# A fused decoder layer on one core: the score masks written by ScalarE, statistics operands padded to 128 partitions, loads moved forward, a new order of work, and identity products on TensorE in three batches

## The diff under test

ScalarE copies the mask into psA ahead of nearly all A scores (all but the first of batch 0 and those of batch 15), and TensorE adds its two matmuls to it. The statistics operands of the two gates have 128 partitions with zeros instead of 16 and 8. Constants and the first batch's key pack, keys, hidden states, v and short filter result are loaded in phase b, into buffers of their own. The output gate takes a tanh instead of an exponential and a reciprocal. Several users of the bank ps_e move to ps_join. The stacks of key and query parts are loaded in two halves. The order of the operations is new: the grams of a batch lie at the end of stage 0 instead of the start of stage 1. In batches 0 to 2, TensorE multiplies an identity (bf16, 128x256 columns, into psO, read by nobody) a listed number of times ahead of 16 operations, 140 times a batch.

```diff
@@ phase_b, SyncE: loads for phase cx behind those of the filter @@
+                if group == EARLY_AT:
+                    sp.dma_start(temp[:, 0:1], bass.AP(dram["logit_temp"].tensor, 0, [[0, P], [1, 1]])).then_inc(early["const_loaded"], 16)
+                    sp.dma_start(static[:, 0], bass.AP(dram["conv_res_logit"].tensor, 0, [[0, P], [1, H]])).then_inc(early["const_loaded"], 16)
+                    sp.dma_start(early["causal"][:], dram["level_masks"][:, LEVELS + 2]).then_inc(early["const_loaded"], 16)
+                elif group == EARLY_AT + 2:
+                    sp.dma_start(early["keypack0"][:], dram["keypack"][0]).then_inc(early["pack_loaded"], 16)
+                elif group == EARLY_AT + 4:
+                    sp.dma_start(early["k_tok"][:, 0], dram["k_tok"][0]).then_inc(early["pack_loaded"], 16)
+                    sp.dma_start(early["hT0"][:], dram["hT"][0]).then_inc(early["hT_loaded"], 16)
+                elif group == EARLY_AT + 6:
+                    sp.dma_start(keep["shared"][:, 0, 0], dram["v_tok"][0]).then_inc(early["vs_loaded"], 16)
+                    sp.dma_start(keep["shared"][:, 0, 1], dram["short_tok"][0]).then_inc(early["vs_loaded"], 16)
...
@@ constants of phase cx @@
+WARM_TURNS = 3
+WARM = {"gram0": 20, "p2": 12, "a0": 8, "b0": 4, "c0": 4, "state": 4, "rhs1": 4, "a1": 4, "b1": 4, "c1": 4, "out": 4, "tT": 48, "gate1": 4,
+        "oT8": 8, "og1": 4, "og2": 4}
...
-C_ORDER = [(0, "ld_pack"), (6, "eB11"), (3, "oge"), (6, "sB12"), (1, "gram0"), (6, "eB12"), (6, "sB13"), (6, "eB13"),
...
+C_ORDER = [(0, "tt"), (3, "og2"), (3, "oge"), (1, "rv"), (4, "kA1"), (3, "ogs"), (3, "ctxT"), (2, "tT"), (2, "tTc"), (3, "cTc"),
+           (1, "sums0a"), (1, "sq0"), (7, "rstdb"), (1, "p2"), (1, "xur"), (4, "sA1"), (4, "mA1"), (4, "ld_K1"), (4, "kA2"),
+           (1, "sums1a"), (1, "sq1"), (7, "st_x2"), (2, "gate1"), (2, "gelu1"), (4, "sA2"), (4, "mA2"), (4, "kA3"), (6, "tu0"),
...
+           (1, "sums2"), (5, "sB12"), (5, "eB12"), (0, "gram0"), (0, "nat0"), (4, "sA13"), (4, "mA13"), (5, "sB13"),
+           (5, "eB13"), (0, "att0"), (5, "pv2"), (4, "kA14"), (5, "sB14"), (5, "eB14"), (4, "sA14"), (2, "ostat"), (2, "st8"),
+           (2, "oT8"), (4, "mA14"), (2, "oT8c"), (4, "kA15"), (0, "gram1"), (0, "nat1"), (0, "ld_vs"), (6, "statb"),
...
-        wg1_stats = sb("wg1_stats", [16, D])
+        wg1_stats = sb("wg1_stats", [P, D])
...
-        wog1_stats = sb("wog1_stats", [8, P])
+        wog1_stats = sb("wog1_stats", [P, P])
...
-        statsT = sb("statsT", [16, TT, P])
+        statsT = sb("statsT", [P, TT, P])
...
-        ogT = sb("ogT", [8, TT, P])
+        ogT = sb("ogT", [P, TT, P])
...
+        def masked_by_act(b, k):
+
+            return b < B - 1 and b + k > 0
...
+        ident_half = ident[:].bitcast(BF16)
...
@@ phase_cx, SyncE @@
-            sp.dma_start(temp[:, 0:1], bass.AP(dram["logit_temp"].tensor, 0, [[0, P], [1, 1]])).then_inc(const_loaded, 16)
-            sp.dma_start(static[:, 0], bass.AP(dram["conv_res_logit"].tensor, 0, [[0, P], [1, H]])).then_inc(const_loaded, 16)
-            sp.dma_start(causal[:], dram["level_masks"][:, LEVELS + 2]).then_inc(const_loaded, 16)
-            part("ld_pack", 0)
-            part("ld_vs", 0)
-            part("ld_hT", 0)
+            sp.dma_start(long[0][:], dram["long_tok"][:, :, 0]).then_inc(vs_loaded[0], 16)
+            sp.wait_ge(S_zero, 2)
...
@@ phase_cx, TensorE @@
-            pe.wait_ge(S_zero, 1)
+            pe.wait_ge(S_zero, 3)
+
+            def keep_warm(n):
+
+                for _ in range(n):
+                    nc.tensor.matmul(psO[:, 0], ident_half[:, 0:P], ident_half, start=True, stop=True, skip_group_check=True)
 
             def part(op, b):
                 par = b % 2
+                if b < WARM_TURNS:
+                    keep_warm(WARM.get(op, 0))
...
-                    if k == 0:
-                        pe.wait_ge(stack_loaded[slot], STACK_LOADS * uses(b))
+                    if k % HP == 0:
+                        pe.wait_ge(stack_loaded[slot][k // HP], STACK_LOADS * uses(b))
...
-                    if b + k > 0:
-                        pe.wait_ge(maxed, HEAD_STEPS * b + k - two)
-                    nc.tensor.matmul(bank.rearrange("p t q -> p (t q)"), ident_bf[:],
-                                     mask_q[:, t].rearrange("p s k -> p (s k)"), start=True, stop=False, skip_group_check=True)
+                    if masked_by_act(b, k):
+                        pe.wait_ge(mask_written, HEAD_STEPS * b + k)
+                    else:
+                        if b + k > 0:
+                            pe.wait_ge(maxed, HEAD_STEPS * b + k - two)
+                        nc.tensor.matmul(bank.rearrange("p t q -> p (t q)"), ident_bf[:],
+                                         mask_q[:, t].rearrange("p s k -> p (s k)"), start=True, stop=False, skip_group_check=True)
...
@@ phase_cx, ScalarE @@
+                elif op[:2] == "kA":
+                    k = int(op[2:])
+                    if masked_by_act(b, k):
+                        if b == 0 and k == 1:
+                            act.wait_ge(prep_step, 6)
+                        act.wait_ge(maxed, HEAD_STEPS * b + k)
+                        nc.scalar.activation(psA[:].rearrange("p t q -> p (t q)"), mask_q[:, k % 2].rearrange("p s k -> p (s k)"),
+                                             ACT.Copy).then_inc(mask_written, 1)
...
-                    nc.scalar.activation(og[:, 0], ps_e[:, 256:258], ACT.Exp, bias=bog2[:, 1:2], scale=-1.0).then_inc(og_exp, 1)
+                    nc.scalar.activation(og[:, 0], ps_e[:, 256:258], ACT.Tanh, bias=bog2[:, 1:2], scale=0.5).then_inc(og_exp, 1)
...
```

More of the change, by code:

```diff
@@ L570, with phase_b @@
 DEPTH = 4
+EARLY_AT = 4
 FIR_COLS = P + HB
-def phase_b(nc, sems, dram, keep, used):
+def phase_b(nc, sems, dram, keep, used, early):
     with ExitStack() as ctx:
@@ L598, in phase_b @@
         CHAIN_STEPS = 2 * (CH - 2)
+        temp, static, const_step, act_const = (early[n] for n in ("temp", "static", "const_step", "act_const"))
         block = ctx.enter_context(nc.Block())
@@ L624, in _ @@
             store(1)
+            sp.wait_ge(early["const_loaded"], 48)
+            sp.wait_ge(early["pack_loaded"], 32)
+            sp.wait_ge(early["hT_loaded"], 16)
+            sp.wait_ge(early["vs_loaded"], 32)
             sp.wait_ge(long_stored, 32)
@@ L648, in _ @@
                 nc.scalar.activation(out, psum[n][:].rearrange("p c t b -> p (t b) c"), ACT.Copy).then_inc(kept, 1)
+                if group == EARLY_AT + 2:
+                    act.wait_ge(early["const_loaded"], 48)
+                    act.wait_ge(const_step, 1)
+                    nc.scalar.activation(temp[:, 2:3], temp[:, 1:2], ACT.Exp, scale=-1.0).then_inc(act_const, 1)
+                    nc.scalar.activation(static[:, 1], static[:, 0], ACT.Exp, scale=-1.0).then_inc(act_const, 1)
+                elif group == EARLY_AT + 6:
+                    act.wait_ge(const_step, 2)
+                    nc.scalar.activation(temp[:, 4:5], temp[:, 3:4], ACT.Ln).then_inc(act_const, 1)
         @block.gpsimd
@@ L685, in _ @@
                 nc.vector.tensor_tensor(below1, below1, out1, ALU.add).then_inc(chain_single, 1)
+                if j == 5:
+                    dve.wait_ge(early["const_loaded"], 48)
+                    nc.vector.scalar_tensor_tensor(temp[:, 1:2], temp[:, 0:1], -1.0, temp[:, 0:1], ALU.mult, ALU.max).then_inc(const_step, 1)
+                elif j == 12:
+                    dve.wait_ge(act_const, 2)
+                    nc.vector.tensor_scalar(temp[:, 3:4], temp[:, 2:3], 1.0, None, ALU.add).then_inc(const_step, 1)
+                    nc.vector.tensor_scalar(static[:, 2], static[:, 1], 1.0, None, ALU.add).then_inc(const_step, 1)
+                elif j == 20:
+                    dve.wait_ge(const_step, 3)
+                    nc.vector.reciprocal(static[:, 0], static[:, 2]).then_inc(const_step, 1)
+                    dve.wait_ge(act_const, 3)
+                    nc.vector.scalar_tensor_tensor(temp[:, 5:6], temp[:, 0:1], 0.0, temp[:, 4:5], ALU.max, ALU.add).then_inc(const_step, 1)
+                elif j == 21:
+                    dve.wait_ge(const_step, 5)
+                    nc.vector.reciprocal(temp[:, 1:2], temp[:, 5:6]).then_inc(const_step, 1)
             dve.wait_ge(lower_set, 2)
@@ L789, in phase_cx @@
         norm_w = sb("norm_w", [P, 1])
[L790 to L796, removed]
+        temp, static = early["temp"], early["static"]
+        causal = early["causal"]
+        keypack = [early["keypack0"], sb("keypack1", [P, FC, TT, NS, P])]
+        hT = [early["hT0"], sb("hT1", [P, FC, L])]
+        k_toks = early["k_tok"]
         k_tok = [k_toks[:, i] for i in range(2)]
@@ L847, in phase_cx @@
         w_loaded = sem("w_loaded")
-        const_step = sem("const_step")
-        act_const = sem("act_const")
-        wo_ready = sem("wo_ready")
+        const_step = early["const_step"]
         S_zero = sem("S_zero")
```

(100 more changed lines are left out.)

82 lines of the change are left out of this document (35 added, 47 removed), and 35 rows, old and new, of the table C_ORDER.

## The program it belongs to

```python
def _L0_attn_ref(hidden_states, Wq, ..., Wo):          # 16 batches of 256 tokens x 256 features, 4 heads of 64
    q_in = silu(causal_dwconv(hidden_states @ Wq, wq_conv))      # the same for k_in, v_in
    ...
    # chunkwise delta rule (chunks of 32), a short and a long FIR filter of v, the statistics of four branches
    # (mean, variance, mean |x|, l2 norm) -> gate MLP over [h, statistics] -> softmax mix of the branches,
    # output gate MLP over [h, statistics of the mix], rmsnorm, Wo
...
# then: x1 = x + attn(layernorm(x))
#       x2 = x1 + xattn(layernorm(x1), ctx_1024), 16 heads of 16: softmax(q k^T / 4 with mask, where masked: -inf) v, Wo
#       out = x2 + ffn(layernorm(x2)): gate and up (704 wide) with fake-quantised activations and weights, silu, down
```

## Where the time went without the edit

| what | value |
|---|---|
| median of three runs | 1472.16 us (1468.46 to 1473.65) |
| the profiled execution | 1471.29 us, span 1469.5 us |
| mean granted TensorE clock | 0.873 |
| PE busy | 1236.4 us (84%), 9554 matmuls |
| DVE busy | 1020.4 us (69%) |
| ACT busy | 804.6 us (55%) |
| POOL busy | 668.0 us (45%) |
| A score masks by TensorE (L1370) | 97.3 us busy, x248, 392 ns of one |
| A row maxima by DVE (L2051) | 170.2 us busy, x248, 686 ns of one |
| B exponentials by ACT (L1636) | 142.9 us busy, x240, 595 ns of one |

### Profiler output for the unedited kernel

How to read it: one execution, slowest core, us unless ns; L and a number is a source line. 1 busy time by engine, 2 the same in 40 slices (tenths; PEclk the granted TensorE clock), 3 DMA queues, 4 the chain that set the end, 5 groups by cost and what they waited for, 6 DMA issues and landing times. The chain is left out here.

```text
span 1469.5 us, 28786 instructions
## 1 busy us (share of the span) xinstructions
PE 1236.4 (84%) x9554; PEld 867.9 (59%) x9554; DVE 1020.4 (69%) x2165; ACT 804.6 (55%) x1500; POOL 668.0 (45%) x2173
## 2 busy tenths in 40 slices
PE   4999999691577989999999999999999987874754
PEld 3767676591465666667666766676676644442223
DVE  4998897698254366667776876777677646624888
ACT  2687787211234435666666666666666543334766
POOL 3677775661113543464455446544644552113300
PEclk9999999555555578999999999999999999887879
DMA  2334343775311424534543554345333522304006
GB/s 78 123 129 159 123 158 121 173 176 156 108 42 60 101 83 91 130 92 122 106 109 103 130 109 104 103 105 133 99 91 84 132 65 47 69 16 165 1 3 198
DMA packets 139204, 154.17 MB, mean 105 GB/s; under 512 B 45466, under 2 KB 103986, under 8 KB 139058
## 3 DMA queue, kind: packets, MB, share of 16 engines
q1 hardware_dynamic: 139058, 152.34, 38.8%
HBM read 93.32 MB, written 58.72 MB: 103 GB/s over the span
## 5 line engine op out<-in xcount | busy, mean ns | idle before, releaser
L2051 DVE TENSOR_REDUCE x_maxima<-x_psA 128x2 f32<-128x512 f32 x248 | 170.2, 686 | 144.5 <-PE x_psA L1374 142.7
L1636 ACT ACTIVATE x_PT<-x_psB 128x512 f32<-128x512 f32 x240 | 142.9, 595 | 89.0 <-PE x_psB L1398 87.0
L279 DVE SCALAR_TENSOR_TENSOR a_conv<-a_ps_proj,taps,a_conv 128x253 f32<-128x253 f32 (+2 forms) x288 | 115.6, 471 | 25.3 <-ACT a_conv L333 25.3
L502 PE MATMUL a_ps_proj<-a_hT,wqkv 128*128 128x256 f32 x384 | 102.3, 414 | 12.6 <-DVE a_conv L279 8.9
L1370 PE MATMUL x_psA<-x_mask_q,x_ident_bf 128*128 128x512 bf16 x248 | 97.3, 392 | 12.3 <-DVE x_maxima L2051 12.0
L1673 POOL TENSOR_SCALAR x_var_eps<-x_mean_var 128x2 f32<-128x2 f32 x16 | 3.4, 215 | 209.5 <-DVE x_mean_var L1822 209.5
L1374 PE MATMUL x_psA<-x_Ks,x_Qs 96*128 96x256 bf16 x496 | 97.7, 278 | 0.0
L1395 PE MATMUL x_psB<-x_mask_k,x_ident_bf 128*128 128x512 bf16 x240 | 93.1, 388 | 5.1 <-ACT x_PT L1636 5.1
L1398 PE MATMUL x_psB<-x_Qs,x_Ks 98*128 98x256 bf16 x480 | 92.9, 274 | 0.0
L502 PEld LDWEIGHTS a_ps_proj<-a_hT,wqkv 128*128 128x128 f32 x384 | 75.3, 207 | 27.0 <-issue 11.0
L1374 PEld LDWEIGHTS x_psA<-x_Ks,x_Qs 96*128 96x128 bf16 x496 | 49.6, 100 | 36.0 <-issue 2.7
(11 more groups left out here) (389 smaller groups left out, 3502.7 us busy)
## 6 DMA issues: line engine op xcount, KB each, us to landing
scratch_keypack<-a_keypack SPq DMA_DIRECT2D x16, 768.0 KB, 3.4
c_keypack<-scratch_keypack SPq DMA_DIRECT2D x16, 768.0 KB, 4.3
x_Ks<-scratch_k_parts SPq DMA_DIRECT2D x96, 128.0 KB, 4.3
b_matrix<-in_long_padded SPq DMA_DIRECT2D x16, 512.0 KB, 5.6
scratch_k_parts<-x_parts_k SPq DMA_DIRECT2D x32, 192.0 KB, 3.3
scratch_q_parts<-x_parts_q SPq DMA_DIRECT2D x32, 192.0 KB, 2.3
x_Qs<-scratch_q_parts SPq DMA_DIRECT2D x16, 384.0 KB, 7.9
a_x_in<-in_x SPq DMA_DIRECT2D x16, 256.0 KB, 2.7
```

What stands on the lines that cost most here:

```text
L279: nc.vector.scalar_tensor_tensor(acc, ps_proj[PROJ_BANK[p]][:, c, 0:L - j], taps[:, p, c, TAPS - 1 - j:TAPS - j], acc, ALU.mult, ALU.add). ...
L502: last = nc.tensor.matmul(ps_proj[PROJ_BANK[p]][:, o], wqkv[:, p, c, o * P:(o + 1) * P], hT[par][:, c], start=c == 0, stop=c == FC - 1)
L1636: nc.scalar.activation(PT[:, k % (2 * GROUP)], bank_B(b, k)[0], ACT.Exp, scale=XD ** -0.5).then_inc(pexp_ready, 1)
L2051: nc.vector.tensor_reduce(maxima[:, t, 2 * pair:2 * pair + 2], bank_A(b, k)[0], AX.X, ALU.max).then_inc(maxed, 1)
```

## Forecast, written ahead of the run

Phase cx was taken as limited by its starting wait, then TensorE's clock at 0.50 until about 560 us, then TensorE itself. 1472 - 17 (start) - 36 (clock) - 31 (steady turns) = 1388 us, range 1345 to 1432.

## On the chip

The kernel now needs 5.0% less time.

The changed kernel takes 1397.39 us (median of four, 1392.08 to 1401.83) against 1471.31 us for the kernel before (median of four, one run more than in the table of before): a ratio of 0.950, 95% interval 0.946 to 0.954. The profiled execution has a span of 1396.0 us, 73.5 us less than before, at a mean granted clock of 0.915 instead of 0.873.

What follows compares the result with a forecast made beforehand.

Steps and rivals of the forecast that it cites:

- The start: Start of phase cx: first loads made in phase b let the first gram begin near phase b's end, saving 17 us.
- the vector work between the grams stays: Start of phase cx: VectorE's work between the grams was taken to remain, with no saving counted for it.
- The clock: First three turns of phase cx: identity products lift TensorE's clock from 0.50 to 1.0, saving 36 of about 200 us.
- the products themselves filling waits: First three turns: identity products occupy TensorE's waits, an assumption within the 36 us estimate.
- The steady turns: Later twelve turns: 239 masks leave TensorE, worth at most 53 us; 31 us counted, turns from 50.7 to 48 us.
- The other side: ScalarE in listed order delays every A score; steady turns reach 56 us, kernel 1491 us; chance of slower 0.07.
- The end of phase cx: Last part of phase cx, ahead of phase f: claimed to stay as it was, no saving counted.

## Afterwards

### Why the forecast total held while three of its terms did not

The forecast was 1388 us, as 17 us from an earlier start, 36 us from a higher clock in the first turns, 31 us from masks taken off TensorE, and nothing behind them. Measured were 1397 us. That the sum came out is luck in good part, since misses cancelled. Up to batch 3's state 53 us were forecast and 24 came, in the twelve turns behind it 31 were forecast and 29.5 came, and in the drain none was forecast and 20 came. The new order of the work, which turned out to carry most of the gain, had no term of its own in the sum.

**The main cause is the new order of the work, with the bank moves, the split loads, the early loads and the set-up work moved with them.** With the identity products taken out and the masks given back to TensorE, the kernel still took 1404.2 us where the kernel before took 1474.6 (ratio 0.953, 0.949 to 0.957): 70 us of gain. ScalarE's masks add to it, and the identity products take a little away. The runs do not separate the order from the bank moves, the split loads, the early loads and the tanh; cutting the padding back, in the kernel without products, changed the time by nothing that the runs resolve (1390.8 against 1386.6 us). The stretches say only where the gain lies: 37 us between the end of phase b and batch 3's state (10 of them ahead of the first state's update), 14 us in the twelve steady turns, 18 us in the drain behind the last state.

**The start, forecast at -17 us: mis-sized.** The forecast read a wait of 23.58 us for the first keys as time to be won by loading early. But most of it was not the load: the vector work of phase b ended only at 350.4 us, and no engine began phase cx before 350.7 us; the load took the last 6.6 us up to 357.27 us. VectorE in the kernel before, its last work of phase b and then two rows from the start of phase cx:

```profile
343.35 7.09 DVE L696 STREAM_TRANSPOSE X<-b_M 128x1024 f32<-128x1024 f32 x4
...
352.01 3.47 DVE L1793 MEMSET x_Ks<- 2x4096 bf16 x1 [0.91 <-issue]
356.28 3.47 DVE L1793 MEMSET x_Ks<- 2x4096 bf16 x1 [0.80 <-issue]
```

In the changed kernel the early loads were there, and TensorE still stood 17.69 us until phase b had ended. From phase b's end to the first state's update it took 19.8 us instead of 29.0, so 9 us were won, and phase b happened to end 3.4 us later. The forecast also held that the vector work between the grams stays. It did not: the two memsets shown went to GpSimd and the preparation of two constants into phase b, and TensorE waited 1.5 us for VectorE at the second gram instead of 6.2. Without the products the first gram began 0.9 us behind the end of phase b instead of 6.6, and the second 3.6 us behind the first instead of 8.3; of the 10 us won there, about 6 are the early loads and about 5 the moved set-up work. A wait is put down to what came last; what else ended shortly ahead of it bounds the gain.

**The clock, forecast at -36 us: right in kind for the old order, wrong for this one.** The mechanism exists. Put into the kernel before, alone, the same 420 products lifted the granted clock between 440 and 460 us from 0.50 to 0.91, cut the stretch to batch 3's state from 174.1 to 148.2 us, and took the kernel to 1444.7 us (ratio 0.983, 0.977 to 0.988). The Trainium skill, TensorE: Matmul & The Clock Gate, section "What's actually happening", says that the throttled clock is the default and that activity releases it; these rows agree, since the clock rose where the products were added. But in the new order, without products, the clock stood at 0.51 and 0.57 from 380 to 420 us and the same stretch took only 140.2 us; with products, at clock 1.00 by 400 us, it took 146.3. With TensorE's masks the pair was 137.3 and 145.6. The new order had already taken away the waits that the products were to fill (one of 8.6 us for the gate's statistics became 2.4 us), and the products then stood in line ahead of needed matmuls. The step that failed is "the products themselves filling waits". The pairs of stretches are one trace each, but both have the same sign. By whole-kernel time the loss is small: ratios of 0.950 with and 0.943 without products, whose intervals (0.946 to 0.954 and 0.938 to 0.948) overlap a little. Doubling the products points the same way, and clearly: 1432.6 us, and 34.5 us more up to batch 3's state.

**The steady turns, forecast at -31 us for the masks: the sum is right (29.5 us), its cause only half.** With TensorE's masks back in the otherwise changed kernel, twelve turns took 593.8 us instead of 577.6. So the masks give 16 us, and the order with what goes with it gave the other 13. In whole time, with products, 1397.4 against 1408.7 us; without products, 1386.6 against 1404.2 (ratios 0.943 and 0.953, intervals apart). Each mask had held TensorE 0.22 us, so twelve turns of 16 freed 42 us, of which 16 arrived. The profile shows where the rest went. The window 600 to 700 us (busy time of PE, PEld, DVE, ACT, POOL, then the granted clock), first of the changed kernel with TensorE's masks, then of the changed kernel itself:

```profile
600.00:700.00 100.00, 96.71 (x859) 69.94 (x858) 72.00 (x166) 60.00 (x120) 52.77 (x190) 1.00 0.37 109
```

```profile
600.00:700.00 100.00, 93.71 (x846) 70.64 (x853) 75.20 (x174) 79.24 (x159) 52.63 (x190) 0.98 0.39 117
```

TensorE is busy 3 us less in 100, a part of which is records that are missing (846 matmuls against 853 weight loads), and its clock is below 1.00: it waits more, and behind a gap it runs slow. Waits of PE in 600 to 984 us, eight turns, first with TensorE's masks, then with ScalarE's:

```profile
PE c_ps_gram L1221 <- DVE x_shift L2102: 8.2, 8, 1.0
PE c_ps_e L1336 <- DVE c_stats L2049: 2.1, 8, 0.5
PE x_psB L1448 <- ACT x_PT L1683: 2.0, 8, 0.2
```

```profile
PE c_ps_gram L1221 <- DVE x_shift L2102: 10.2, 8, 1.3
PE x_psB L1448 <- ACT x_PT L1683: 4.9, 8, 0.6
PE c_ps_e L1336 <- DVE c_stats L2049: 4.3, 8, 0.8
```

These waits grew by 0.9 us a turn. The mean clock in these eight turns is 0.97 with ScalarE's masks and 1.00 with TensorE's, which over a turn of 48 us is 1.4 us of work at the full clock, an estimate. Together that is 2.3 us a turn, and the 26 us that did not arrive are 2.2 us a turn. Three neighbouring windows of the changed kernel show a gap and the slow clock behind it:

```profile
764.00:768.00 4.00, 2.73 (x31) 1.77 (x25) 1.22 (x5) 2.41 (x5) 3.12 (x10) 1.00 0.09 25
768.00:772.00 4.00, 3.93 (x81) 3.17 (x77) 3.82 (x9) 3.37 (x9) 2.57 (x14) 0.85 0.21 58
772.00:776.00 4.00, 4.00 (x19) 3.32 (x18) 1.58 (x4) 1.91 (x5) 2.71 (x14) 0.73 0.81 280
```

After 4 us with 2.73 busy, the clock is 0.85 and 0.73 in the next 8 us. Such a drop stands in six of the eight turns. This link is read from the trace; no run removed the gap.

**The other side was real.** The strongest way to a slower kernel was named as ScalarE in listed order holding back every A score, with turns of 56 us. In the old order something close to it happened, and worse: with ScalarE's mask copy right behind each maximum, turns took 65 to 73 us and the kernel 1734 us (ratio 1.178). ScalarE waited 89 of 400 us at those copies for the maximum. TensorE in turn waited less for the copies themselves (7.9 us) than for the exponentials (32.0 us) and gate functions (21.9 us) listed behind them. The Trainium skill, PSUM — Partial Sum Buffer, section "Engine vs sequencer instructions", calls the queues of ScalarE, VectorE and GpSimdE "strict FIFO"; that run agrees: scores were written by 802.1 us, but their exponential began at 803.6, right behind a mask copy that had waited for a maximum until 803.0. In the new list other operations stand between a maximum and its copy in ten of the sixteen cases; that this is what avoids the waits is argued from the list. ScalarE also changes its function table less often. Table loads in 600 to 984 us, eight turns, before and after:

```profile
L1636 ACT ACT_TABLE_LOAD x15 | 19.2, 1283 | 0.3
L1562 ACT ACT_TABLE_LOAD x8 | 10.3, 1283 | 0.1
L1586 ACT ACT_TABLE_LOAD x7 | 9.0, 1283 | 0.1
```

```profile
L1633 ACT ACT_TABLE_LOAD x8 | 10.3, 1283 | 0.1
L1683 ACT ACT_TABLE_LOAD x8 | 10.3, 1283 | 0.1
```

Thirty loads became sixteen, which frees ScalarE of some 2 us a turn, against the 9.5 us that sixteen copies of 596 ns add. The order and the tanh seem to be needed together: the new list puts the output gate's last function between the two gelus (L1633, L1609), and as a tanh it needs no load of its own there, while an exponential behind a gelu brings one in every turn of both traces. ScalarE came to 38 us of a 48 us turn (300.67 of 384 us), where 42 had been forecast.

**The end of phase cx, forecast unchanged: missed.** Phase f did stay (135.3 and 136.1 us). But behind the last state's update the drain fell from 202.3 to 181.9 us, and stayed at 182 to 185 us in every variant of the new order, with or without masks and products; in the old order with products it was 199.1. So it belongs to the order and what no run separates from it. In the new list all B scores of a batch stand in stage 5, where four of sixteen, and five of the exponentials, stood in stage 6, which makes the batch's way shorter; that this is the reason was argued from the list and not tried alone.

### What to carry to other kernels

Work given to another engine pays only if the list of that engine has room at that point: here the same mask copies gave 16 us over twelve turns in one order, and right behind each maximum in another they cost the kernel over 260 us. Filler products for the clock pay where TensorE has idle time that nothing else will use, and must be measured again once the order has changed, since they then stand on the path. Before a wait for a load is booked as gain, look at what else ended just ahead of it, such as the last work of the phase before.

### What the runs showed of the hardware

- A busy TensorE at 0.50: in phase b, 32.34 of 35 us busy with matmuls of 64 weight columns by 32 columns, the clock stayed at 0.50 throughout (300 to 335 us of the changed kernel).
- The turn behind the first state's update took 45.9 us at clock 0.50 before, 34.6 us at clock 0.60 in the new order with neither products nor ScalarE's masks, and 36.4 us in the changed kernel, whose clock the products had raised (0.90 at 375 to 410 us).
- Zero rows in the statistics matmuls went with an earlier return of the clock (0.91 against 0.63 at 420 to 440 us), and with a steady clock of 0.94 to 0.98 instead of 0.98 to 1.00. Each is one trace, and the kernel's time did not resolve it.
- Phase b ended anywhere from 345.3 to 356.5 us in the six kernels of the new order, whose phases a and b are the same, so a few us of any one span are no effect of a change behind it.
